# Group sums and the softmax transpose on VectorE, the key copy on ScalarE, and longer ternary rounding passes in a two-layer audio tower

**Trace summary.** The page is one execution under the profiler, slowest core; times in us unless marked ns, Lnnn a source line. Parts: engine busy times, 40 slices in busy tenths (PEclk is TensorE's granted clock), DMA queues, the critical chain, the costliest instruction groups (busy, mean ns, idle before and its releaser), DMA issues. The chain is left out here.

```text
span 670.4 us, 10168 instructions
## 1 busy us (share of the span) xinstructions
PE 648.0 (97%) x3310; PEld 460.7 (69%) x3310; DVE 493.6 (74%) x961; ACT 242.8 (36%) x415; POOL 220.4 (33%) x226
## 2 busy tenths in 40 slices
PE   7998999999999999989999999999999999989994
PEld 3466777766666677759888887666665665657883
DVE  4968777777777777667655557678678768879886
ACT  1333223322233332265343322222222222367783
POOL 3114444444444444415754420000000000015995
PEclk8999999999999999999999999999999999999998
DMA  8702232223233432000150002253434325100001
GB/s 251 279 0 95 110 111 110 109 109 109 110 133 133 156 125 109 17 0 1 33 125 0 1 1 73 88 143 98 118 101 126 111 79 151 25 0 1 0 1 56
DMA packets 18955, 57.04 MB, mean 85 GB/s; under 512 B 3969, under 2 KB 3969, under 8 KB 18929
## 3 DMA queue, kind: packets, MB, share of 16 engines
q1 hardware_dynamic: 18928, 56.71, 26.5%
HBM read 55.78 MB, written 0.92 MB: 85 GB/s over the span
## 5 line engine op out<-in xcount | busy, mean ns | idle before, releaser
L1278 PE MATMUL bank<-xT,wring 128*128 128x448 f32 (+1 forms) x456 | 152.8, 484 | 0.6 <-ACT xT L509 0.6
L1278 PEld LDWEIGHTS bank<-xT,wring 128*128 128x128 f32 x456 | 80.0, 190 | 67.5 <-issue 66.5
L379 POOL TENSOR_TENSOR rstd<-mv,half 112x1 f32<-112x1 f32 x32 | 17.6, 551 | 261.3 <-DVE mv L725 250.0
L396 POOL TENSOR_TENSOR regB<-regB 128x512 bf16<-128x512 bf16 x48 | 55.8, 1162 | 125.7 <-DVE regB L838 125.7
L1227 PE MATMUL acc<-zT,woring 128*128 128x448 f32 x240 | 96.3, 544 | 0.0
L1227 PEld LDWEIGHTS acc<-zT,woring 128*128 128x128 f32 x240 | 43.3, 190 | 33.7 <-issue 33.4
L397 POOL TENSOR_TENSOR regA<-regB 128x512 bf16 (+1 forms) x48 | 56.9, 1185 | 8.2 <-POOL regB L396 7.3
L1290 PE MATMUL bank<-wring,xT 128*112 128x128 f32 x512 | 59.0, 272 | 0.0
L1290 PEld LDWEIGHTS bank<-wring,xT 128*112 128x112 f32 x512 | 58.1, 177 | 0.6
L816 DVE TENSOR_TENSOR smT<-bank,clip 112x448 f32<-112x448 f32 x32 | 20.0, 625 | 45.4 <-PE bank L1205 45.4
L557 ACT ACTIVATE sm<-sm 112x28 f32<-112x28 f32 x32 | 7.2, 226 | 126.7 <-DVE sm L796 126.7
(11 more groups left out here) (187 smaller groups left out, 1242.5 us busy)
## 6 DMA issues: line engine op xcount, KB each, us to landing
wring<-wqkv SPq DMA_DIRECT2D x16, 768.0 KB, 4.7
regB<-wf SPq DMA_DIRECT2D x16, 768.0 KB, 6.6
regB<-words SPq DMA_DIRECT2D x128, 66.0 KB, 2.2
woring<-wo SPq DMA_DIRECT2D x32, 256.0 KB, 2.7
wring<-wq SPq DMA_DIRECT2D x16, 384.0 KB, 3.3
regA<-w_tok SPq DMA_DIRECT2D x4, 512.0 KB, 8.3
wrope<-wr SPq DMA_DIRECT2D x8, 256.0 KB, 4.0
regA<-x SPq DMA_DIRECT2D x4, 448.0 KB, 8.9
```

Of the source, the lines that this page charges most:

```text
L396: link(nc.gpsimd.tensor_tensor(qr[:, cc], absw[s][:, cc], qd[:, cc], ALU.add))
L1278: last = mm(dst[:, cols_], w[:, at + k * P:at + (k + 1) * P], xT[:, k, cols_], start=(k == 0), stop=(k == KD - 1))
```

**Starting point.**

| what | before |
|---|---|
| time, median of 3 | 674.04 us (673.44 to 674.77) |
| profiled execution: its own time / its span | 672.14 us / 670.4 us |
| PE busy (share of the span) | 648.0 us (97%) |
| DVE busy | 493.6 us (74%) |
| ACT busy | 242.8 us (36%) |
| POOL busy | 220.4 us (33%) |
| DMA bytes, mean rate | 57.04 MB, 85 GB/s |
| mean granted TensorE clock, share of full | 0.994 |
| TensorE's longest summed wait: bank L1205 <- DVE smP L805 | 3.7 us in 3 waits |

**Task.**

```python
# first layer's MLP weights
def ternary_quant(w_fp32, g=64):
    w = w_fp32.astype(bfloat16)
    w_g = w.reshape(-1, g)
    scale = clip(mean(abs(w_g), axis=-1, keepdims=True), 1e-08, None)
    q = clip(round(w_g / scale), -1, 1)
    return (q * scale).reshape(w.shape)
# first attention: k, q, v = W_K x, W_Q x, W_V x for each head, causal within a clip
attn = softmax(masked(k . q) / sqrt(128));  z = attn . v;  out = W_O z
# second attention: a shared 128-wide latent gives k_pass and v, and 64 rotary columns are added to q and k
scores = (q_pass . k_pass + q_rot . k_rot) * 192 ** -0.5;  probs = softmax(causal(scores));  out = probs . v
```

**Modification.** Each tile's 112 tokens are spread over 128 slots, four groups of 28 tokens in 32 slots, in the tensors of inputs, queries and latents; scores, values and softmax have 128 partitions. VectorE turns the softmax weights in blocks of 32x32, and TensorE's transposes go. The weights of the MLP are loaded a second time in a layout that has the 64 members of a group along the free axis; ScalarE takes their absolute values, VectorE reduces them, and the scales go to DRAM and come back broadcast. Rounding runs in passes of 1536 columns, one head later. ScalarE copies the keys. TensorE's order in a head is now queries, keys, weighted values, values, scores, projection. The core of the diff:

```diff
-        xT = sb("xT", [P, KD, NT], F32)
+        xT = sb("xT", [P, KD, TILES * P], F32)
-        qT = sb("qT", [P, NT], F32)
+        qT = sb("qT", [P, TILES * P], F32)
+        def spread(x, tiles=slice(0, TILES)):
+            return x[:, tiles.start * P:tiles.stop * P].rearrange("p (g c) -> p g c", c=GP)[:, :, 0:GT]
 # SyncE
+            def group_scales(b, s):
+                sp.wait_ge(gscale_ready, b + 1)
+                sp.dma_start(scales0[b].rearrange("h (g c) -> (h g) c", c=GCOLS), gscale[s][:]).then_inc(gscale_out, 16)
+                sp.wait_ge(gscale_out, 16 * (b + 1))
+                for h in range(2):
+                    rows_ = slice(h * QG, (h + 1) * QG)
+                    sp.dma_start(qs[s][rows_, :],
+                                 scales0[b, h:h + 1, :].to_broadcast([QG, 1536])).then_inc(qs_in[s], 16)
...
                 sp.dma_start(wf[s], wf0[j]).then_inc(wf_in[s], 16)
+                if not at(j, HEADS - 1):
+                    group_load(j + 1, 1 - s)
+                if not first(j, 2):
+                    group_scales(j, s)
 # GpSimd
-                for c in chunks:
-                    cc = slice(512 * c, 512 * c + 512)
-                    pool.wait_ge(diff_ready, 3 * j + c + 1)
+                cc = slice(512 * c, 512 * (c + n))
+                pool.wait_ge(diff_ready, 3 * j + c + n)
...
 # ScalarE, a head
                     act.wait_ge(a["q_done"], j + 1)
-                    nc.scalar.activation(qT[:], bq[:, 0:NT], ACT.Copy).then_inc(a["q_used"], 1)
+                    nc.scalar.activation(spread(qT), dense(bq), ACT.Copy).then_inc(a["q_used"], 1)
+                    act.wait_ge(a["k_done"], j + 1)
+                    nc.scalar.activation(kT[:], key_bank[n][s][:, 0:NT], ACT.Copy).then_inc(a["k_used"], 1)
...
                         raw(j + 1, 1 - s, u if s == 0 else u + 1)
+                    if n == 0 and not at(j, HEADS - 2) and not at(j, HEADS - 1):
+                        group_abs(j + 2, s, u + 1)
 # VectorE
-                nc.vector.tensor_copy(smP[:].rearrange("p t (b j) -> p t b j", j=SEQ),
-                                      sm[:, 3].unsqueeze(2).to_broadcast([TT, TILES, CPT, SEQ])
-                                      ).then_inc(a["p_ready"], 1)
+                link(nc.vector.tensor_copy(smP[:, :, 0:GT].rearrange("p t (b j) -> p t b j", j=SEQ),
+                                           sm[:, 3].unsqueeze(2).to_broadcast([P, TILES, GT // SEQ, SEQ])))
+                link(nc.vector.transpose(smQ[:].rearrange("p t c -> p (t c)"), smP[:].rearrange("p t c -> p (t c)")))
+                nc.vector.tensor_tensor(smT[:].rearrange("p t (g c) -> p t g c", c=GT),
+                                        smQ[:, :, 0:GT].unsqueeze(2).to_broadcast([P, TILES, GROUPS, GT]),
+                                        clip[:].rearrange("p (g c) -> p g c", c=GT).unsqueeze(1).to_broadcast(
+                                            [P, TILES, GROUPS, GT]), ALU.mult).then_inc(a["pt_ready"], 1)
+            def group_sums(b, s):
+                dve.wait_ge(absg_ready, b + 1)
+                nc.vector.tensor_reduce(gsum[:], absg[s].rearrange("p (c i) -> p c i", i=QG), AX.X,
+                                        ALU.add).then_inc(gsum_ready, 1)
+                dve.wait_ge(gsum_ready, b + 1)
...
+                nc.vector.tensor_scalar(gscale[s][:], gsum[:], 1.0 / QG, SCALE_FLOOR, ALU.mult,
+                                        ALU.max).then_inc(gscale_ready, 1)
             def head0(j, s, u):
-                key_back(0, j, s)
...
-                weights_back(0, j - 1)
...
-                scales(j, 0)
-                nearest(j, s, 0)
-                scales(j, 1)
-                nearest(j, s, 1)
-                scales(j, 2)
+                if not first(j):
+                    nearest(j - 1, 1 - s, u if s == 1 else u - 1)
+                if not at(j, HEADS - 1):
+                    group_sums(j + 1, 1 - s)
                 softmax(0, j, s)
-                nearest(j, s, 2)
 # TensorE, a head
+                        queries(n, w, ALL_TILES).then_inc(a["q_done"], 1)
                         pe.wait_ge(a["k_used"], j)
                     if n == 0 and not first(j):
-                        keys(w, slice(0, NT)).then_inc(a["k_done"], 1)
+                        keys(w, ALL_TILES).then_inc(a["k_done"], 1)
...
+                    pe.wait_ge(a["q_used"], j + 1)
                     if not first(j):
+                        weigh_values(n, j - 1, ps)
                         pe.wait_ge(a["v_used"], j)
...
-                        queries(w, slice(0, NT)).then_inc(a["q_done"], 1)
-                    if not first(j):
-                        turn_weights(n, j - 1)
-                    if n == 0 and not first(j):
-                        group_sums(j, s, 0)
...
                     for t in range(TILES):
-                        last = mm(score_bank[n][s][0:TT, tok(t)], qT[:, tok(t)], kT[:, tok(t)], start=(n == 0),
+                        last = mm(score_bank[n][s][:, tok(t)], qT[:, slots(t)], kT[:, tok(t)], start=(n == 0),
                                   stop=(n == 0 or t == TILES - 1))
```

More of the change, by code:

```diff
@@ L35 @@
 NT = TILES * TT
+GROUPS = 4
+GT, GP = TT // GROUPS, 32
 IN, D = 1024, 512
@@ L44 @@
 QG = 64
+GCOLS = 1536 // QG
 NIB = 8
@@ L109, in at, with audio_tower @@
     return isinstance(j, int) and j == n
-def audio_tower(nc, x, w_tok, cols, rows, wqkv0, wo0, wf0, wkva, wq1, wr1, wo1,
+def audio_tower(nc, x, w_tok, cols, rows, wqkv0, wo0, wf0, wg0, scales0, wkva, wq1, wr1, wo1,
                 words, scales1, out):
@@ L168, in audio_tower @@
         wrope = sb("wrope", [P, KD, P], F32)
-        qT = sb("qT", [P, NT], F32)
+        qT = sb("qT", [P, TILES * P], F32)
         kT = sb("kT", [P, NT], F32)
-        vv = [sb(f"vv{s}", [TT, TILES, DH], F32) for s in range(2)]
+        vv = [sb(f"vv{s}", [P, TILES, DH], F32) for s in range(2)]
         zT = sb("zT", [P, NT], F32)
-        qrT = sb("qrT", [P, NT], F32)
+        qrT = sb("qrT", [P, TILES * P], F32)
         krT = sb("krT", [P, 2, NT], F32)
-        latn = sb("latn", [TT, TILES, RANK], F32)
-        latT = sb("latT", [P, NT], F32)
+        latn = vv[0][0:TT]
+        latT = sb("latT", [P, TILES * P], F32)
         wkva_s = sb("wkva_s", [P, KD, 2 * P], F32)
[L178 to L183, removed]
+        smM = sb("smM", [P, TILES, TT], F32)
+        smP = sb("smP", [P, TILES, GP], F32)
+        smQ = sb("smQ", [P, TILES, GP], F32)
+        smT = sb("smT", [P, TILES, TT], F32)
+        sm = sb("sm", [P, 4, TILES, SEQ], F32)
+        sm1 = sb("sm1", [P, 3, TILES], F32)
+        silu = [qT[:, 0:NT], kT[:]]
         hT = [sb(f"hT{s}", [P, NT], F32) for s in range(2)]
@@ L187, in audio_tower @@
         hsq = zT
-        ssq = qrT
+        ssq = qrT[:, 0:NT]
         dq = sb("dq", [P, 3, DQ], U16)
+        wg = [nc.alloc_sbuf_tensor_at(f"wg{s}", [P, 1536], F32, offset=floor + 2 * NB0 * 1536 + 4 * 1536 * s)
+              for s in range(2)]
+        qs = [krT[:].rearrange("p i c -> p (i c)")[:, 0:768].bitcast(BF16), part(regB, 12288, 1536, BF16, 1)]
+        absg = [dq[:].rearrange("p a b -> p (a b)")[:, s * 1536:(s + 1) * 1536].bitcast(BF16) for s in range(2)]
+        gsum = sb("gsum", [P, GCOLS], F32)
+        gscale = [sb(f"gscale{s}", [P, GCOLS], BF16) for s in range(2)]
         sc_h = sb("sc_h", [P, NB1 * NSC], F16)
@@ L199, in audio_tower @@
         ident = sb("ident", [P, P], F32)
-        clip = sb("clip", [TT, TT], F32)
-        causal = sb("causal", [TT, TT], F32)
+        clip = sb("clip", [P, TT], F32)
+        causal = sb("causal", [P, TT], F32)
         ones = sb("ones", [P, 2], F32)
-        groups = sb("groups", [P, P], BF16)
         zeros = sb("zeros", [P, D], BF16)
-        seen = sb("seen", [TT, SEQ], F32)
-        unseen = [sb(f"unseen{n}", [TT, SEQ], F32) for n in range(2)]
+        seen = sb("seen", [P, SEQ], F32)
+        unseen = [sb(f"unseen{n}", [P, SEQ], F32) for n in range(2)]
         shift = sb("shift", [P, 1], I32)
@@ L232, in audio_tower @@
         abs_ready, sgn_ready = sem("abs_ready"), sem("sgn_ready")
-        sum_done, sum_used = sem("sum_done"), sem("sum_used")
+        wg_in, qs_in = [sem(f"wg_in{s}") for s in range(2)], [sem(f"qs_in{s}") for s in range(2)]
+        absg_ready, gsum_ready, gscale_ready = sem("absg_ready"), sem("gsum_ready"), sem("gscale_ready")
+        gscale_out = sem("gscale_out")
         diff_ready, tern_ready = sem("diff_ready"), sem("tern_ready")
@@ L275, in tok, with slots, dense, only @@
             return slice(t * TT, (t + 1) * TT)
+        def slots(t):
+            return slice(t * P, (t + 1) * P)
+        def spread(x, tiles=slice(0, TILES)):
+            return x[:, tiles.start * P:tiles.stop * P].rearrange("p (g c) -> p g c", c=GP)[:, :, 0:GT]
+        def dense(x, tiles=slice(0, TILES)):
+            return x[:, tiles.start * TT:tiles.stop * TT].rearrange("p (g c) -> p g c", c=GT)
+        ALL_TILES = slice(0, TILES)
+        def only(t):
```

(143 more changed lines are left out.)

106 lines of the change are left out of this document (47 added, 59 removed).

**After the run.** New time over old: 0.968, so faster.

The kernel takes 652.45 us (651.3 to 653.24) where it took 673.74 us (672.25 to 674.77): a ratio of 0.968, with a 95% interval of 0.9661 to 0.97, or 21.3 us less. The profiled execution's span falls from 670.4 to 650.6 us, 19.8 us.

A forecast was written before the change was run, and what follows sets the result against it. The prediction took TensorE to bound both attention stages; 14 us saved in the first and 4 us in the second, together 18 us, gave 657 us, range 650 to 669, with chance 0.86 for faster by over 0.2%.

The forecast's parts named there:

- The sum for the first attention: TensorE, first attention: 1.04 us removed per head, about 0.09 added by score loads; net 0.95 over 15 heads, 14 us.
- two terms put at nothing: TensorE, first attention: values already stream 128 columns and should stay; weighted values got no change in the sum.
- The sum for the second attention: TensorE, second attention: only transposes go, 0.38 us less 0.09 and rotary scores; about 0.25 over 16 heads, 4 us.
- the forecast that a projection, queries and keys give the softmax half of a head to get ready: Before the weighted values: softmax must be complete, but a projection, queries and keys come first, half of a head.
- The rival: VectorE's head outgrows TensorE's: sum 3.3 us, comparison 4.3, perhaps 0.6 more per head, about 683 us; slower had chance 0.10.
- The step that saw too little: VectorE's load: gives up key copy and three scale evictions; gains a 1536-element sum, a transpose and longer rounding passes.

**Why the prediction was right, and what it did not see.**

**The main cause.** TensorE sets the pace of both attentions, and the change takes four transposes from each head and three group sums from each head of the first attention: a head of the first attention falls from 15.31 to 14.38 us, 13.1 us over fourteen heads, and one of the second by 0.24 us, 3.3 us. Put back as products that nothing reads, the group sums alone cost the new kernel 9.7 us (662.16 us) and the transposes alone 12.0 us (664.41 us): together 21.7 us, where 21.3 us were gained. That the two agree so closely is in part chance. In the change itself, wider loads of other products gave back some 4 us (an estimate: 0.12 us in a head of the first attention, 1.05 removed less 0.93 measured, and 0.14 us in one of the second, 0.38 less 0.24, fifteen heads each), and about as much came from places that the two runs do not touch.

**The sum for the first attention was right, with some luck.** 0.95 us a head had been computed: from the starts of neighbouring rows 0.38 for the transposes and three times 0.22 for the sums, less 0.09 for wider loads in the scores. Measured are 0.93 us. Distances of starts gave what was removed, 1.04 us; the lengths in the rows, 0.55 and 0.38 us, overlap their followers and would have given 1.69 us. The luck is in two terms put at nothing: the values, which were to stay as they were, grew from 3.49 to 3.59 us with 128 columns loaded for 112, and the weighted values fell from 0.95 to 0.87 us. They nearly cancel.

**The sum for the second attention was right**: 0.25 us a head computed and 0.24 us found, which is 3.3 us over the fourteen heads that could be compared and would be 4 us over sixteen.

**What the sum left out**, and why the time lies 4.5 us under the predicted 657 us: the first head's wait for its softmax. Before, VectorE did two chunks of rounding ahead of it, with products of 1.26 us beside GpSimd, and TensorE stood 1.83 us. With rounding one head later, VectorE goes straight to the softmax, and the wait is gone; in the kernel before with TensorE's work cut and the rounding left in its place it stayed, at 1.85 us. The first head and what stands before it brought 3.5 us, of which one head's share explains 0.9. The ends of the two attentions and the last stage gave about 2 us. Against this stand 1.6 us lost at the MLP's start to a lower clock in the profiled execution and 0.5 us at the second attention's start. There the forecast that a projection, queries and keys give the softmax half of a head to get ready does not hold: no projection comes ahead of the first weighted values, the softmax is complete at 398.15, and TensorE stands 0.88 us until they start at 398.25. The two spans differ by 1.5 us less than the two medians.

**The rival was priced wrongly, and was nearer than it looked.** Slower, at 683 us, was to come from a VectorE head longer than TensorE's, with the sum at the strided rate (3.3 us) and the comparison at its contended length (4.3 us). Both took 1.75 us. GpSimd is idle during the comparison; the sum reads bfloat16 elements in a row where the strided reduction read float32 elements seven apart, and which of the two differences made it faster was not tried. What had been read as the contended speed of an instruction, 1.43 us from 163.69 to 165.12, was in good part a wait for GpSimd's instruction, which ended at 164.57.

**The step that saw too little** is the one that books the longer rounding passes as load on VectorE and credits them nothing. GpSimd's long pass is a condition of the gain; VectorE's is not. With both engines in passes of 512, one behind the other as the new order has them, the same kernel takes 665.48 us, 13.0 us more: GpSimd then works between VectorE's chunks, VectorE's products stretch from 0.43 us to between 1.2 and 1.3 us, its head grows to 15.25 us, and TensorE waits for queries that ScalarE copies late. With VectorE in passes of 512 and GpSimd in one of 1536 it takes 652.06 us. So it is not the launches: what counts is that GpSimd begins only when VectorE's two-input products are over. VectorE's wait of 2.98 us for the scores, its spare time in a head, is 2.04 us with short passes on VectorE alone and gone with short passes on both. Short passes spread over the head, as in the kernel before, were not tried in the new order.

The Trainium skill, page "SBUF — State Buffer", section "Who interferes with whom", states that a VectorE instruction with two SBUF inputs contends with a GpSimd instruction that reads SBUF, and that whichever comes second is blocked until the first is done. The rows agree on both sides: products of 0.43 us at 1.21 us beside GpSimd, and GpSimd's 1.15 us at 1.53 us where it started 0.16 us after a VectorE comparison. The same section exempts an instruction with one SBUF input outside certain fast modes; the sum, begun 0.16 us before GpSimd, kept its 1.75 us and left GpSimd at 3.08.

**Cutting the same work out of the kernel before** (products of 16 columns for 512, one transpose for four) brought it to 661.79 us only. So half of the gain needs no other part of the change. The rest may come from the removal being complete and from the new places of the other work; this run does not split those, since one transpose and the short products were left, the first head's wait too, and its profiled execution had two stretches at a lower clock. The key copy on ScalarE was not tried by itself. Of the order, only the place of the weighted values was tried: the new kernel with them behind the values again takes 657.12 us, because in every second head of the second attention the values then wait up to 0.7 us for the key copy.

**What to carry to other kernels.**

Where one engine is back to back, price what leaves it by the distance between starts of neighbouring rows, not by their lengths. Then look whether the engines that take the work over still fit into the shorter round. For VectorE and GpSimd it matters when each runs and not only how much: finish all of a block's two-input products on one before the other begins, and leave the reductions and the waits for the time that they share.

**What the hardware showed that was not expected.**

A VectorE instruction held up by GpSimd shows in the rows as a long instruction, not as idle time: the scale row of 24 columns took 1.41 us in the kernel after and ended 0.05 us behind GpSimd's instruction.

The granted clock fell at the MLP's first gate products. Windows of the kernel after (from:to, length, busy of PE, PEld, DVE, ACT, POOL with counts, then PEclk, DMA share, GB/s):

```profile
281.00:284.57 3.57, 2.36 (x17) 1.57 (x17) 2.87 (x10) 2.85 (x5) 1.10 (x2) 1.00 0.00 0
284.57:288.00 3.43, 3.43 (x17) 3.43 (x18) 2.98 (x6) 2.46 (x4) 0.00 (x0) 0.53 0.00 0
```

And of the kernel before:

```profile
298.00:301.74 3.74, 2.58 (x18) 1.61 (x17) 3.00 (x11) 2.95 (x6) 1.10 (x2) 1.00 0.00 0
301.74:305.40 3.66, 3.66 (x33) 3.66 (x33) 2.97 (x6) 2.71 (x5) 0.00 (x0) 1.00 0.02 4
```

Ahead of it TensorE was busy for about two thirds of the stretch in both. Yet the same products ran for the most part at the lower level of 1.2 GHz in one profiled execution (granted clock 0.53), taking 5.27 us, and at 2.4 GHz in the other, taking 3.66 us: 1.6 us. Of the experiments' profiled executions four had it, among them that of the kernel before with TensorE's work cut (5.12 to 5.27 us), and two had not (3.66 us), both of them of the kernel after with an edit. So the change does not decide it. The two without ran on another chip than the four with; what decides it was not tried.
